# Decoder layer on one core: the value products of self attention issued in pairs of key blocks

### What is the reference?

```python
# self attention, causal, 4 key/value heads shared by 4 query heads each, rotary on q and k
scores = einsum('bhqd,bhkd->bhqk', rot(q), rot(k)) / sqrt(16)
attn   = softmax(where(causal, scores, -inf))
x = layernorm(x + (attn @ v) @ Wo + bo)
# cross attention over the 77 context rows, 16 heads
x = layernorm(x + xattn(x, ctx))
# feed forward, 256 -> 1024 -> 256, activations and weights rounded to 127 steps per tensor
x = layernorm(x + qlinear(gelu(qlinear(x, w1, b1)), w2, b2))
```

### What was edited?

The value products of an even unit are no longer issued in its own turn; at each odd unit those of the even one and of the odd one are issued one behind the other, after the odd unit's turn of scores. Exponentials get a fourth buffer; its room comes from `sums_f`, which now lies in the memory of `xk_pt`. The fills are shared out anew: two parts behind each scores, none behind the place where an even unit's values were, and two parts for both units' width behind the pair. By the formula `EARLY`, the number of fills made two groups ahead, goes from 21 to 23 of 36.

```diff
--- before.py
+++ after.py
@@ -88,7 +88,7 @@
             att = Attention(nc, attention, keep, ident)
             with ExitStack() as first:
                 over = project(nc, first, io, scratch, ident, att, xv, xk_pt, ctx_stored)
-                attend(nc, keep, io, scratch, ident, att, residual, x2T, xv, xmax, weights, ctx_stored, over)
+                attend(nc, keep, io, scratch, ident, att, residual, x2T, xv, xk_pt, xmax, weights, ctx_stored, over)
         ffn(nc, keep, io, scratch, ident, residual, x2T, xmax, weights, out)
 
 
@@ -575,9 +575,10 @@
         self.NU, self.NF = NU, NF = len(units), len(fills)
         self.NMAX = NMAX = 3
         self.LATE = LATE = 5
-        SLOT_SHARE = (2, 3, 3)
-
-        slot_work = [part * (x[3] + 64) for x in units for part in SLOT_SHARE]
+        slot_work = []
+        for u in range(NU):
+            here = units[u][3] + 64
+            slot_work += [2 * here, 2 * here, 2 * (here + units[u - 1][3] + 64) if u % 2 else 0]
         slot_end = [sum(slot_work[:k + 1]) / sum(slot_work) for k in range(3 * NU)]
         head_start = 1 - slot_end[3 * LATE - 1]
         self.EARLY = EARLY = int(NF * head_start)
@@ -699,7 +700,7 @@
     nc.vector.tensor_scalar(scale, largest, MIN_RANGE, 1.0 / QP, ALU.max, ALU.mult).then_inc(done, 1)
 
 
-def attend(nc, keep, io, scratch, ident, att, residual, x2T, xv, xmax, weights, ctx_stored, over):
+def attend(nc, keep, io, scratch, ident, att, residual, x2T, xv, xk_pt, xmax, weights, ctx_stored, over):
 
 
 
@@ -708,7 +709,7 @@
     NU, NF, EARLY = att.NU, att.NF, att.EARLY
     LATE, TURN_UNIT, TURN_AFTER = att.LATE, att.TURN_UNIT, att.TURN_AFTER
     NDIAG = sum(x[4] for x in units)
-    NBUF = 3
+    NBUF = 4
     k_self, v_self, guard_self, guard_self_done = att.k_aug, att.v_aug, att.guard_in, att.guard_done
     N = 2 * B
     M = N * NG
@@ -744,7 +745,8 @@
         w_largest = m_.sb("w_largest", [P, 2])
         w_over_all = m_.sb("w_over_all", [P, 2])
         w_inv = m_.sb("w_inv", [P, 2])
-        sums_f = m_.sb("sums_f", [P, N, TH // 8])
+        sums_f = xk_pt[:, :, :, :].rearrange("p s c t -> p (s c t)")[:, 0:2 * N * TH // 8].bitcast(F32).rearrange(
+            "p (n j) -> p n j", n=N)
 
         q_self = att.q_aug
         q_aug = q_self[:, :, :, :].rearrange("p g h t -> p (g h t)").rearrange("p (n g h t) -> p n g h t", n=2, g=NG, h=HG)
@@ -1218,7 +1220,9 @@
                 for u in range(NU):
                     for x in range(3):
                         if x == 2:
-                            self_values(b, g, u)
+                            if u % 2:
+                                self_values(b, g, u - 1)
+                                self_values(b, g, u)
                             if u == LATE and after:
 
                                 pe.wait_ge(self_exp, b * (NG * 2 * NU) + (g * 2 * NU + 2 * TURN_UNIT + 4))
```

### Where does the old version spend its time?

The page is one execution under the profiler, slowest core; times in us unless marked ns, Lnnn a source line. Parts: engine busy times, 40 slices in busy tenths (PEclk is TensorE's granted clock), DMA queues, the critical chain, the costliest instruction groups (busy, mean ns, idle before and its releaser), DMA issues. The chain is left out here.

```text
span 974.6 us, 17951 instructions
## 1 busy us (share of the span) xinstructions
PE 836.8 (86%) x5404; PEld 364.2 (37%) x5404; DVE 733.1 (75%) x2013; ACT 596.9 (61%) x838; POOL 246.0 (25%) x285
## 2 busy tenths in 40 slices
PE   7968569999999998999999887778888888969585
PEld 4624113333333333333333333444555434531253
DVE  2869958888799887888898624475666545789797
ACT  2632327667666766777667576465666645269885
POOL 2000021122111221122121435211522211137076
PEclk9977659999999999999999999798899867879799
DMA  7565253222222112222112226877588663112022
GB/s 238 169 203 169 63 172 95 92 69 70 70 69 73 53 59 92 89 71 63 49 61 86 71 78 155 195 192 199 170 208 202 171 188 105 60 65 87 0 77 98
DMA packets 82952, 109.55 MB, mean 112 GB/s; under 512 B 26661, under 2 KB 57898, under 8 KB 79786
## 3 DMA queue, kind: packets, MB, share of 16 engines
q1 hardware_dynamic: 80938, 108.12, 37.5%
q10 hardware_dynamic: 1920, 0.25, 0.2%
HBM read 65.73 MB, written 41.86 MB: 110 GB/s over the span
## 5 line engine op out<-in xcount | busy, mean ns | idle before, releaser
L1286 ACT ACTIVATE tl_probs<-tl_scores_ps 128x1024 f32<-128x1024 f32 (+3 forms) x384 | 294.1, 813 | 159.5 <-PE tl_scores_ps L1071 158.6
L669 DVE CUSTOM_DVE_ANT_0 sa_unused<-sa_mx_ps,sa_mask 128x512 bf16<-128x512 f32 (+3 forms) x512 | 222.0, 486 | 34.5 <-PE sa_mx_ps L652 29.5
L652 PE MATMUL sa_mx_ps<-sa_k_aug,sa_q_aug 96*128 96x512 bf16 (+3 forms) x768 | 215.5, 342 | 22.4 <-DVE sa_part_max L669 11.7
L1071 PE MATMUL tl_scores_ps<-sa_q_aug,sa_k_aug 98*128 98x512 bf16 (+3 forms) x768 | 184.8, 331 | 22.9 <-DVE sa_guard L693 6.6
L673 DVE TENSOR_REDUCE sa_part_max<-sa_mx_ps 128x1 f32<-128x512 f32 x256 | 164.8, 683 | 26.0 <-PE sa_mx_ps L652 23.9
L1086 PE MATMUL tl_u_ps<-tl_probs,sa_v_aug 128*32 128x512 f32 (+3 forms) x1536 | 165.3, 503 | 1.6 <-POOL tl_probs L1490 1.5
L1490 POOL TENSOR_SCALAR_AFFINE_SELECT tl_probs<-tl_probs 128x512 f32<-128x512 f32 x128 | 81.1, 634 | 333.8 <-ACT tl_probs L1286 333.5
L652 PEld LDWEIGHTS sa_mx_ps<-sa_k_aug,sa_q_aug 96*128 96x128 bf16 x768 | 69.9, 98 | 175.3 <-DVE sa_part_max L669 103.0
L1339 ACT ACTIVATE tl_probs<-tl_scores_ps 77x1024 f32<-77x1024 f32 x64 | 65.1, 1017 | 59.8 <-PE tl_scores_ps L1151 55.2
L1071 PEld LDWEIGHTS tl_scores_ps<-sa_q_aug,sa_k_aug 98*128 98x128 bf16 x768 | 63.9, 98 | 97.2 <-ACT tl_probs L1286 37.6
L1151 PE MATMUL tl_scores_ps<-sa_q_aug,tl_k_aug 98*77 98x512 bf16 x128 | 44.8, 436 | 27.4 <-DMA sa_q_aug<-tl_guard 19.2
(11 more groups left out here) (164 smaller groups left out, 1108.2 us busy)
## 6 DMA issues: line engine op xcount, KB each, us to landing
u_self<-tl_u_sb SPq DMA_DIRECT2D x32, 256.0 KB, 3.2
u_cross<-tl_u_sb SPq DMA_DIRECT2D x28, 256.0 KB, 4.2
q_parts<-pj_parts SPq DMA_DIRECT2D x8, 768.0 KB, 3.7
sa_q_aug<-q_parts SPq DMA_DIRECT2D x16, 384.0 KB
xq_parts<-tl_parts SPq DMA_DIRECT2D x8, 768.0 KB, 6.8
sa_q_aug<-xq_parts SPq DMA_DIRECT2D x16, 384.0 KB, 5.6
pj_xT<-in_xT SPq DMA_DIRECT2D x8, 512.0 KB, 5.4
sa_q_aug<-q_parts SPq DMA_DIRECT2D x16, 256.0 KB
```

Source lines behind the costliest of these rows:

```text
L652: mm = pe.matmul(self.mx_ps[:, f % NMAX, at:at + w], self.q_aug[0:ROWS, g, h, c * P:(c + 1) * P], self.k_aug[0:ROWS, g, k0:k0 + w], start= ...
L669: last = nc.vector.tensor_tensor_reduce(self.unused[:, f % self.NMAX, at:at + w], scores_in, self.mask[:, TH - w:TH], 1.0, -3.0e38, ALU.ad ...
L1071: mm = pe.matmul(scores_ps[:, x, y, 0:w], k_self[0:ROWS + 2, g, kb * P:(kb + 1) * P], q_self[0:ROWS + 2, g, 2 * x + y, half * TH + q0:half ...
L1286: nc.scalar.activation(probs[:, u % NBUF, 2 * x:2 * x + 2, 0:w], scores_ps[:, x, :, 0:w], ACT.Exp, scale=QK_SCALE).then_inc(self_exp, 1)
```

### How long did it take before?

| | before |
|---|---|
| runs | 971.41 us median of 3 (968.3 to 976.85) |
| profiled execution | 976.32 us, its span 974.6 us |
| TensorE busy | 836.8 us (86% of the span) |
| VectorE busy | 733.1 us (75%) |
| ScalarE busy | 596.9 us (61%) |
| GpSimd busy | 246.0 us (25%) |
| value products of self attention (L1086) | 165.3 us busy, idle before 1.6 us |
| exponentials of self attention (L1286) | 294.1 us busy, idle before 159.5 us, 158.6 of it for scores |

### Did it help?

Change in run time: +4.2%.

The change makes the kernel slower: 1011.76 us (median of 4 runs, 1007.26 to 1016.2) against 974.13 us before in the same series, a ratio of 1.042 with a 95% interval of 1.0366 to 1.0474. The profiled execution took 1011.33 us, its span is 1009.6 us.

What follows compares the result with a forecast made beforehand. TensorE was taken to bound self attention, busy 96.04 of 100 us. Fewer visits save 21 us, less 2 us for small waits and 2 us for the last two groups: net 17 us, giving 954 us, between 944 and 967.

Steps and rivals of the forecast that it cites:

- TensorE bounds the stage: Self attention: TensorE is busy 96.04 us in a steady 100 us, so shortening its sequence shortens the stage until VectorE binds.
- a visit to the value products has a fixed price of about 0.22 us: TensorE's switch from bf16 products to four-strip fp32 products and back: 0.147 us independent of width plus 0.07 us before it.
- 96 pairs so save 21 us: Self attention, all 16 groups: halving TensorE's visits to the value products was to save 21 us over 96 pairs.
- VectorE binds next: Self attention: VectorE, busy 87.53% of the old time, would need 92% of the new one.
- three banks hold 2.1 us of fills against a pair of 1.9 us: Behind a pair: VectorE's store of 36 fills' worth at about 0.69 us each just covers the time without new fills.
- small waits: Fills around a pair of full units: the banks are just enough, so waits give back 2 us of the saving.
- ScalarE behind at 66.77 us busy in 100: Steady self attention: ScalarE is the third busiest engine, behind TensorE at 96.04 us and VectorE at 87.53 us.
- the last two groups: End of self attention: few fills or none, leaning on ScalarE, so 2 us of the saving is given back.
- way to the other side: Three banks run dry each pair, PE waits for VectorE: 38 us lost against 21 gained, about 988 us; slower had chance 0.07.

### Why was the prediction wrong?

The prediction was 954 us; the kernel takes 1011.76 us, 4.2% more than before.

The main cause is the pairing itself, mainly through ScalarE. While the value products of two key blocks and the three fills behind them (the products from which VectorE takes the row maxima) run, TensorE makes no scores for about 2.6 us. ScalarE can have only two exponentials in store, since scores have two PSUM pairs; it idles 2.2 to 2.6 us a pair, then has four exponentials to do, and the third and fourth scores cannot start before the first two exponentials have given their PSUM pairs back. TensorE, which works in program order, waits for them with everything that stands behind the scores. With the values put back to one unit at a time and everything else of the change kept, the kernel took 974.16 us, a ratio of 1.0005 to the kernel before. With the pairs kept and exponentials of half the columns only, it took 973.21 us (1.0022). In a steady group, the time from one copy of the sums to the same copy of the next of the 16 groups, the pairs cost 2.46 us with whole exponentials and 0.22 us with half ones. The Trainium skill's page "PSUM — Partial Sum Buffer", section "Engine vs sequencer instructions", says that matmuls start and complete in program order; the trace of the changed kernel agrees, as the fill (409.46 us) and the values (409.77) behind a held score (409.23) start only after it.

Point by point:

- The prediction said that TensorE bounds the stage, that a visit to the value products has a fixed price of about 0.22 us, and that 96 pairs so save 21 us. The price was read about rightly: the value products were busy 149.5 us instead of 165.3, and 147.6 against 167.2 where ScalarE and VectorE had half their work of exponentials and maxima. What failed is that this much would come off the time: even there only 6.4 us did (938.46 against 944.84 us). Nor was all of TensorE's busy time its own: with the values one unit at a time, halving the work of the other two took a steady group from 27.71 to 26.55 us with TensorE's work unchanged.
- It then said that VectorE binds next, that three banks hold 2.1 us of fills against a pair of 1.9 us, which is just enough, and put 2 us into its sum for small waits. This is the step that failed, the price of the waits behind a pair. In place of those 2 us, steady groups lost 2.46 us each net of the saving, 32 us over the 13 groups from the first to the fourteenth. And it looked at the wrong store: with VectorE's reductions halved a steady group still took 29.71 of 30.17 us.
- It had ScalarE behind at 66.77 us busy in 100. That is an average. What counts is how long ScalarE can go on without new scores, and four exponentials in a row after that; a full one takes 1.02 us. The sum had no term for it, except in the last two groups.
- Its way to the other side, banks run dry in each pair and 988 us, had the right form, a store that runs empty while TensorE is held, but named VectorE's. VectorE's is real as a second one: with all fills moved behind scores, so that scores come first behind a pair, the kernel took 1007.49 us, and TensorE waited for VectorE's banks instead.
- The new places of the fills and the fourth buffer cost nothing by themselves: without the pairs they change nothing that can be measured. With the pairs the places do count: with the fills shared out as before, a steady group took 29.06 us, so 1.1 of the 2.46 us lie in the fills that stand between a pair and the next scores.

Of the 39.6 us that self attention lost, 32 us are 13 groups at 2.46 us. Another 4.9 us lie in the two groups that go over a turn of the loop: 35.27 and 33.82 us after, 29.65 and 29.61 us before, each taken above its kernel's steady group. Of these, 2.7 us are there with the values one unit at a time too (31.66 and 30.34 us). The last two groups lost some 3 us.

### What carries over to other kernels?

On an engine that feeds two others in program order, moving work together saves a fixed price but lengthens the time in which the others get nothing; set the length of the longest such stretch against what each consumer has in store (here two exponentials, three fills), not its average busy share. Count the store on the consumer's input: here a further buffer behind it did not help (974.16 us with four buffers and no pairs, 971.94 us in the kernel before). No run made the store on the input deeper. A quick test is to halve the consumer's work with all else kept, with the same edit on the old order beside it: where the new order gains far more than the old one, that consumer was the one left short. Put the work in another order as well: here that only changed which of the two ran short.

### What did the runs show of the hardware?

The granted clock at a turn of the loop had not been expected. TensorE is idle there for 2.0 to 2.8 us in every kernel of this case, and the profile shows no wait for it ("issue" in the waits). In the kernel before, it comes back at the full level (windows with length and then busy time of PE, PEld, DVE, ACT and POOL; the clock is the third number from the end):

```profile
249.00:252.40 3.40, 3.40 (x29) 1.10 (x25) 3.25 (x13) 2.60 (x4) 0.63 (x1) 1.00 0.03 7
252.40:254.60 2.20, 0.09 (x5) 0.03 (x2) 0.44 (x1) 1.21 (x3) 0.63 (x1) 1.00 0.01 4
254.60:258.00 3.40, 3.40 (x29) 1.57 (x33) 2.63 (x10) 1.77 (x4) 0.63 (x1) 1.00 0.48 152
```

After the change it falls to 0.50, the lower level of 1.2 GHz, and stays there through the next pair:

```profile
257.00:262.00 5.00, 4.55 (x34) 1.64 (x33) 3.35 (x11) 3.56 (x5) 1.11 (x2) 1.00 0.02 5
262.00:264.20 2.20, 0.26 (x2) 0.00 (x0) 1.30 (x3) 0.39 (x1) 0.16 (x1) 1.00 0.31 115
264.20:267.00 2.80, 2.17 (x13) 1.22 (x13) 0.83 (x5) 1.87 (x4) 0.63 (x1) 0.62 0.45 98
267.00:270.60 3.60, 3.59 (x18) 0.72 (x18) 1.94 (x10) 0.00 (x0) 0.63 (x1) 0.50 0.42 122
```

What decides this is open. TensorE had small holes on both sides of the turn here (busy 4.55 of 5.00 us ahead of it, 2.17 of 2.80 us behind it) and none in the kernel before. But the clock falls without them too. With the values one unit at a time and exponentials and reductions halved, TensorE was idle for 1.99 us at a turn and had no hole on either side, and the clock was at the lower level for the 6 us behind:

```profile
235.30:239.30 4.00, 4.00 (x29) 1.15 (x27) 2.10 (x12) 2.51 (x5) 0.80 (x2) 1.00 0.03 6
239.30:241.30 2.00, 0.04 (x1) 0.00 (x0) 0.66 (x3) 0.17 (x1) 0.47 (x1) 0.89 0.35 127
241.30:244.30 3.00, 2.98 (x15) 1.04 (x15) 0.86 (x6) 0.77 (x2) 0.64 (x1) 0.50 0.43 92
244.30:247.30 3.00, 3.00 (x20) 1.02 (x16) 1.02 (x8) 0.56 (x2) 0.64 (x1) 0.50 0.48 129
```

Nor does the length of the idle time tell the cases apart: with the values one unit at a time and whole work, the clock was 0.63 in the 3 us behind one turn and 1.00 behind the other, after 2.53 and 2.55 us idle. What the lower clock costs can be read: the pair in the last window of the changed kernel takes 3.14 us (267.55 to 270.69), where a pair of the same widths takes 1.64 us in a steady group (409.77 to 411.41).
